# Two attention layers on eight cores: weight products in 128 rows, constant fillers, another order of jobs

**Profile.** How to read it: one execution, slowest core, us unless ns; L and a number is a source line. 1 busy time by engine, 2 the same in 40 slices (tenths; PEclk the granted TensorE clock), 3 DMA queues, 4 the chain that set the end, 5 groups by cost and what they waited for, 6 DMA issues and landing times.

```text
span 61.9 us, 1204 instructions; the slowest of 8 cores (57.7 to 61.9 us)
## 1 busy us (share of the span) xinstructions
PE 55.1 (89%) x464; PEld 41.7 (67%) x464; DVE 34.3 (55%) x85; ACT 32.7 (53%) x75; POOL 7.6 (12%) x18
## 2 busy tenths in 40 slices
PE   0999999998949999998999998699999999999920
PEld 0756547875537768886987874585878787888600
DVE  1024740469997910398572994916978696060330
ACT  0612227446157757948745707637149777978010
POOL 3931689500000000000000000000000000000000
PEclk9999999999999999999999999955899999999996
DMA  0580000000000000000000000000000000000010
GB/s 0 106 216 24 0 0 0 0 0 0 0 0 11 0 0 0 0 0 0 0 11 11 0 0 0 0 0 0 0 0 0 11 0 0 21 0 21 0 32 21
DMA packets 1202, 0.75 MB, mean 12 GB/s; under 512 B 651, under 2 KB 1163, under 8 KB 1196
## 3 DMA queue, kind: packets, MB, share of 16 engines
q1 hardware_dynamic: 1008, 0.52, 3.8%
q10 hardware_dynamic: 188, 0.14, 1.0%
HBM read 0.53 MB, written 0.13 MB: 11 GB/s over the span
## 4 chain that ended last, share of the span: by engine, by line
PE 86%; ACT 5%; DVE 3%; issue 1%; DVEq 0%
PE o_ps L311 39%; PE x_ps L311 22%; PE s_ps L311 16%; PE t_ps L311 9%; ACT g_st L311 2%; ACT ks L311 1%; ACT val L311 1%; ACT o_sb L311 1%; DVE g_st L311 1%; DVE kq L311 1%; DVE rec L311 1%; DVE zeros L311 0%; DVE out_sb L311 0%; DVEq L154 0%; DVE tok_st L311 0%
## 5 line engine op out<-in xcount | busy, mean ns | idle before, releaser
L311 ACT ACTIVATE probs<-x_ps 128x512 f32<-128x512 f32 x32 | 18.0, 596 | 7.0 <-PE x_ps L311 6.5
L311 DVE TENSOR_REDUCE neg_max<-s_ps 128x1 fp32r<-128x1024 f32 (+1 forms) x14 | 16.7, 1219 | 3.4 <-PE s_ps L311 3.3
L311 PE MATMUL o_ps<-probs,val 128*64 128x128 f32 x256 | 17.7, 281 | 0.0
L311 PEld LDWEIGHTS o_ps<-probs,val 128*64 128x64 f32 x256 | 13.9, 138 | 2.7 <-ACT probs L311 0.7
L311 PE MATMUL o_ps<-zeros 128*128 128x256 bf16 x39 | 8.8, 368 | 2.5 <-DVE zeros L311 1.5
L311 PEld LDWEIGHTS o_ps<-zeros 128*128 128x128 bf16 x39 | 4.3, 127 | 4.9 <-DVE zeros L311 1.5
L311 PE MATMUL x_ps<-qs,ks 128*128 128x256 f32 x32 | 6.7, 325 | 0.4 <-ACT ks L311 0.4
L311 PE MATMUL x_ps<-g_st,x_st 128*128 128x256 f32 x32 | 6.5, 305 | 0.0
L311 PEld LDWEIGHTS x_ps<-qs,ks 128*128 128x128 f32 x32 | 5.2, 208 | 1.6 <-DVE qs L311 0.5
L311 PE MATMUL s_ps<-ks,qs 128*128 128x512 f32 x16 | 6.0, 474 | 0.0
L311 DVE RECIPROCAL rec<-t_ps 128x2 f32<-128x2 f32 x6 | 1.0, 170 | 8.8 <-PE t_ps L311 8.7
(11 more groups left out here) (71 smaller groups left out, 51.1 us busy)
## 6 DMA issues: line engine op xcount, KB each, us to landing
pack_a<-pack_a_in SPq DMA_DIRECT2D x1, 128.5 KB, 3.1
xq<-xq_in SPq DMA_DIRECT2D x1, 128.0 KB, 3.1
out<-out_sb SPq DMA_DIRECT2D x4, 32.0 KB, 1.5
pack_t<-pack_t_in SPq DMA_DIRECT2D x1, 123.5 KB, 4.0
pack_w<-pack_w_in ACTq DMA_DIRECT2D x1, 77.0 KB
ident<-ident_in ACTq DMA_DIRECT2D x1, 64.0 KB, 3.1
```

What stands on the lines that cost most here:

```text
L311: made = operation(*operands, **options)
```

**Starting point.**

| what | before |
|---|---|
| time, median of 3 runs | 63.49 us (62.64 to 64.74) |
| the profiled execution, its own time | 63.44 us |
| its span on the slowest core | 61.9 us |
| spans of the 8 cores | 57.7 to 61.9 us |
| PE busy | 55.1 us (89%), 464 instructions |
| VectorE busy | 34.3 us (55%), 85 instructions |
| ScalarE busy | 32.7 us (53%), 75 instructions |
| GpSimd busy | 7.6 us (12%), 18 instructions |
| share of the chain that ended last | PE 86%, ACT 5%, DVE 3% |
| of it by tile | o_ps 39%, x_ps 22%, s_ps 16%, t_ps 9% |

**Task.**

```python
# x: (8, 32, 32, 32); per image N = 1024 tokens of C = 32 channels
def layer0(x):                      # scale = 32 ** -0.5, 8 groups, EPS 1e-3
    h = group_norm(x, gamma, beta)
    q, k, v = h @ wq + bq, h @ wk + bk, h @ wv + bv
    attn = softmax(einsum('bhwc,bHWc->bhwHW', q, k) * scale)   # over all 1024 keys
    return h + (attn @ v) @ wp + bp
def layer1(x):                      # d = 4
    q, k, v = x @ Wf + bf, x @ Wg + bg, x @ Wh + bh
    return gamma * (softmax(q @ k.T) @ v) + x
out = layer1(layer0(x))
```

**Change tried.** The product `P` and its copy by ScalarE are gone. The left weights come repeated over three blocks of columns, their bias column is worked out on VectorE (`mb`, `mr`), and `U` and `W` are formed in 128 rows directly; the rows of `pack_w` beyond 32 are set to zero on VectorE (`z0`, `z1`) and one row comes by a transfer of its own, issued after `z0`. Fillers read a constant in place of a tile of zeros, need no memset, and there are two kinds (`Z` writes `o_ps`, `Y` writes `t_ps`), some of them between the jobs. `V` computes up to 242 columns where it took 114. The lists are in another order: jobs follow one another more evenly, and `M0` stands before `S1.1`.

```diff
 PE_ORDER = (
-    "Z13 P Z1 N Z1 U Z2 W Z3 R0 R2 R1 R3 Z4 G0 V0 G1 Z2 S0.0 G2 S0.1 G3 Z7 G4 S1.0 V1 S1.1 M0 Z5 X0.0 X0.1 S2.0 "
-    "Z1 X0.2 S2.1 X0.3 O0.0 M1 M2 S3.0 X1.0 X1.1 O0.1 X1.2 S3.1 X1.3 T0 X2.0 O1.0 X2.1 X2.2 O1.1 M3 X2.3 T1 X3.0 "
-    "O2.0 K0 K1 O2.1 X3.1 S5.0 S4.0 X3.2 X3.3 O3.0 T2 O3.1 M4 M5 T3 X4.0 K2 K3 X5.0 S6.0 X4.1 X5.1 S7.0 O4.0 S8.0 "
-    "M6 M7 T4 S8.1 X6.0 X7.0 O5.0 X6.1 S9.0 M8 S9.1 X7.1 T5 X8.0 O6.0 X8.1 X8.2 T6 O7.0 M9 X8.3 O8.0 T7 X9.0 X9.1 "
-    "O8.1 X9.2 X9.3 O9.0 T8 O9.1 T9 "
+    "Z19 N Z5 U Z2 R0 R1 R3 Z1 W R2 G0 G1 Z7 S0.0 G2 V0 S0.1 Z6 S1.0 G3 V1 M0 S1.1 Y1 X0.0 X0.1 Z2 S2.0 X0.2 X0.3 "
+    "O0.0 M1 G4 O0.1 X1.0 S2.1 X1.1 T0 S3.0 X1.2 X1.3 O1.0 M2 K0 O1.1 X2.0 X2.1 T1 S3.1 X2.2 X2.3 O2.0 K1 M3 O2.1 "
+    "X3.0 X3.1 S4.0 T2 X3.2 S5.0 X3.3 O3.0 M4 O3.1 X4.0 K2 T3 Z5 X4.1 K3 Z3 M5 S6.0 S7.0 X5.0 O4.0 M6 X5.1 S8.0 "
+    "T4 X6.0 X6.1 S8.1 M7 O5.0 X7.0 S9.0 M8 S9.1 X7.1 T5 X8.0 O6.0 X8.1 X8.2 T6 O7.0 M9 X8.3 O8.0 T7 X9.0 X9.1 "
+    "O8.1 X9.2 X9.3 O9.0 T8 O9.1 Y3 T9 "
 ).split()
 DVE_ORDER = (
-    "Z bn ag msq nm sq ve lo G uh ul wl l0 l1 s0.0 l2 s0.1 l3 l4 s1.0 s1.1 s2.0 s2.1 e0 s3.0 f0 s3.1 h0 d0 y0 e1 "
...
+    "z0 z1 bn mb ag msq nm sq mr ve lo G uh ul l0 wl l1 s0.0 l2 s0.1 l3 s1.0 s1.1 s2.0 l4 s2.1 e0 f0 h0 y0 d0 "
...
         def _(act):
-            act.dma_start(pack_w[:, :], w_in).then_inc(w_loaded, 16)
+            act.dma_start(pack_w[0:C, :], w_in).then_inc(w_loaded, 16)
+            act.wait_ge(dve_done, dve_at("z0"))
+            act.dma_start(pack_w[C:W_ROWS, :], row_in).then_inc(row_loaded, 16)
             act.dma_start(ident[:, :], i_in).then_inc(i_loaded, 16)
...
-                elif kind == "p":
-
-                    q.wait_ge(w_loaded, 16)
-                    q.wait_ge(pe_done, pe_at("P"))
-                    q.run(nc.scalar.copy, wt("pr")[:, 0:GCOLS + C], t_ps[0:W_ROWS, 0:GCOLS + C]).then_inc(act_done, 1)
...
+            filler = nc.const_aps.tensor(1.0, [P, 256], BF16)
...
-                        q.run(nc.tensor.matmul, o_ps[0][:, 0:256], zeros[:, 0:P], zeros[:, :],
-                              start=True, stop=True)
+                        q.run(nc.tensor.matmul, bank[:, 0:256], filler[:, 0:P], filler, start=True, stop=True)
...
+                    q.wait_ge(dve_done, max(dve_at("mr"), dve_at("z1")))
+                    q.run(nc.tensor.matmul, single(s)[:, 0:GCOLS], wt("lq"), wt("rk"),
+                          start=True, stop=True).then_inc(pe_done, 1)
+                elif kind == "W":
...
+                    q.run(nc.tensor.matmul, single(s)[:, 0:C], wt("lv"), wt("rp"), start=True, stop=True)
+                    q.wait_ge(pool_done, pool_at("pr"))
+                    q.run(nc.tensor.matmul, single(s)[:, C:VB], wt("spread"), wt("consts"),
                           start=True, stop=True).then_inc(pe_done, 1)
...
                     for i in range(4):
-                        last = q.run(nc.tensor.matmul, single(s)[:, i * VB:(i + 1) * VB], x_st[:, cols(4 * j + i)],
-                                     w_st[:, GCOLS:WCOLS], start=True, stop=True)
+
+                        width = min(WCOLS, BANK - i * VB)
+                        last = q.run(nc.tensor.matmul, single(s)[:, i * VB:i * VB + width], x_st[:, cols(4 * j + i)],
+                                     w_st[:, 0:width], start=True, stop=True)
...
+                elif s == "mb":
...
+                    q.run(nc.vector.tensor_tensor, with_beta[:, :, :], mixed, beta, ALU.mult).then_inc(dve_done, 1)
+                elif s == "mr":
...
+                        last = q.run(nc.vector.tensor_reduce, wt(name)[0:C, STACK:BIAS_END],
+                                     with_beta[:, part:part + 1, :].to_broadcast([C, 2, W_ROWS]), AX, ALU.add)
```

More of the change, by code:

```diff
@@ L49 @@
 VB = C + 1 + TOK + 1
-WCOLS = GCOLS + VB
+WCOLS = VB + GCOLS
 TURN = TOK + 1
@@ L107 @@
 W_ROWS = C + 1
-W_COLS, W_WIDTH = columns((("lq", W_ROWS), ("rk", GCOLS), ("lv", W_ROWS), ("rp", C), ("pr", WCOLS), ("spread", ROWS),
-                           ("gamma1", 1)))
+CONSTS = TOK + 2
+W_COLS, W_WIDTH = columns((("lq", ROWS), ("lv", ROWS), ("rk", GCOLS), ("rp", C), ("spread", ROWS), ("consts", CONSTS),
+                           ("mixed", 2 * W_ROWS), ("beta", W_ROWS), ("gamma1", 1)))
 T_COLS, T_WIDTH = columns((("two", 2 * (TURN + 1)), ("one", TURN + 1), ("gamma1", 1)))
@@ L119 @@
 PE_ORDER = (
[5 rows of a table removed]
[5 rows of a table added]
 ).split()
 ACT_ORDER = (
[3 rows of a table removed]
[3 rows of a table added]
 ).split()
 DVE_ORDER = (
[3 rows of a table removed]
[3 rows of a table added]
 ).split()
 POOL_ORDER = (
-    "one half ones tok pr strip rstd ident turn one1 pad1 k0 q0 ks "
+    "one half ones tok strip rstd ident pr turn one1 pad1 k0 q0 ks "
 ).split()
@@ L144 @@
 O_KEPT = [s for s in ACT_ORDER if s[0] == "o"]
-COUNTED_PE = [s for s in PE_ORDER if s[0] != "Z"]
+COUNTED_PE = [s for s in PE_ORDER if s[0] not in "ZY"]
 def where(name):
@@ L150, in where, with attention_layers @@
     return int(a or 0), int(b or 0)
-def attention_layers(nc, x_in, a_in, i_in, w_in, t_in, out):
+def attention_layers(nc, x_in, a_in, i_in, w_in, row_in, t_in, out):
     with ExitStack() as ctx:
@@ L172, in attention_layers @@
         pack_a = sb("pack_a", [P, A_WIDTH])
-        pack_w = sb("pack_w", [W_ROWS, W_WIDTH])
+        pack_w = sb("pack_w", [P, W_WIDTH])
+        with_beta = sb("with_beta", [C, 2, W_ROWS])
         pack_t = sb("pack_t", [P, T_WIDTH])
@@ L177, in attention_layers @@
         strip_r = sb("strip_r", [P, P], F32R)
-        zeros = sb("zeros", [P, 256], BF16)
         half_pow = sb("half_pow", [P, 1])
@@ L210, in attention_layers @@
         w_loaded = sem("w_loaded")
+        row_loaded = sem("row_loaded")
         t_loaded = sem("t_loaded")
@@ L257, in single @@
             return {"R0": s_ps[0][:, 0:BANK], "R1": s_ps[0][:, BANK:2 * BANK], "R2": s_ps[1][:, 0:BANK],
-                    "R3": s_ps[1][:, BANK:2 * BANK], "P": t_ps[:, :], "N": x_ps[0][:, :], "U": x_ps[1][:, :],
+                    "R3": s_ps[1][:, BANK:2 * BANK], "N": x_ps[0][:, :], "U": x_ps[1][:, :],
                     "W": t_ps[:, :], "V0": t_ps[:, :], "V1": o_ps[0][:, :]}[s]
@@ L363, in _ @@
                     q.wait_ge(dve_done, dve_at("G"))
-                    q.run(nc.scalar.activation, w_st[:, GCOLS:WCOLS], single("W")[0:ROWS, 0:VB], ACT.Identity,
+                    q.run(nc.scalar.activation, w_st[:, 0:VB], single("W")[0:ROWS, 0:VB], ACT.Identity,
                           scale=g_scale[:, :]).then_inc(act_done, 1)
@@ L428, in _ @@
                 kind = s[0]
-                if kind == "Z":
-                    q.wait_ge(dve_done, dve_at("Z"))
+                if kind in "ZY":
                     before = PE_ORDER[:at]
-                    if "V1" in before:
-                        q.wait_ge(act_done, act_at("v1"))
+                    sums = [where(o)[0] for o in before if o[0] == "O"]
+                    turns = [where(o)[0] for o in before if o[0] == "T"]
+                    if kind == "Z":
+                        bank = o_ps[0]
+                        if sums:
+                            q.wait_ge(act_done, act_at(f"o{sums[-1]}"))
+                        elif "V1" in before:
+                            q.wait_ge(act_done, act_at("v1"))
+                    else:
+                        bank = t_ps
+                        if turns:
+                            q.wait_ge(dve_done, last_turn_read(turns[-1]))
+                        elif "V0" in before:
+                            q.wait_ge(act_done, act_at("v0"))
+                        elif "W" in before:
+                            q.wait_ge(dve_done, dve_at("wl"))
@@ L435, in _ @@
                     for _ in range(int(s[1:])):
-                        q.run(nc.tensor.matmul, o_ps[0][:, 0:256], zeros[:, 0:P], zeros[:, :],
-                              start=True, stop=True)
+                        q.run(nc.tensor.matmul, bank[:, 0:256], filler[:, 0:P], filler, start=True, stop=True)
                     continue
                 j, k = where(s)
-                if kind == "P":
-                    q.wait_ge(w_loaded, 16)
-                    q.run(nc.tensor.matmul, t_ps[0:W_ROWS, 0:GCOLS], wt("lq")[0:C, :], wt("rk")[0:C, :],
-                          start=True, stop=True)
-                    q.run(nc.tensor.matmul, t_ps[0:W_ROWS, GCOLS:GCOLS + C], wt("lv"), wt("rp"),
+                if kind == "N":
+                    q.wait_ge(a_loaded, 16)
+                    q.wait_ge(dve_done, dve_at("msq"))
+                    q.run(nc.tensor.matmul, single(s)[:, 0:2], avg, moments[:, :],
+                          start=True, stop=True).then_inc(pe_done, 1)
+                elif kind == "U":
+                    q.wait_ge(w_loaded, 16)
+                    q.wait_ge(row_loaded, 16)
+                    q.wait_ge(dve_done, max(dve_at("mr"), dve_at("z1")))
+                    q.run(nc.tensor.matmul, single(s)[:, 0:GCOLS], wt("lq"), wt("rk"),
```

(80 more changed lines are left out.)

**Effect.** New time over old: 0.931, so faster.

The changed kernel takes 58.75 us (median of 4 executions, 58.65 to 58.96) against 63.43 us (62.64 to 64.74) for the kernel before: a ratio of 0.931, 95% interval 0.922 to 0.940. The ratio and its interval are over the fast executions alone, without the 64.74 us of the kernel before, so it is not the quotient of the two medians, 0.926. The scatter went with the time: all executions of the changed kernel lie within 0.3 us, those of the kernel before within 2.1 us.

The account below looks back on a forecast made before the run. TensorE was taken to set the end, its rate differing between cores. Sum: 63.5 - 2.9 (rise) - 1.0 (order) - 1.3 (later drop) + 0.5 (fillers) + 0.8 (lagging core) = 59.6 us, range 57.8 to 61.8.

Parts of the forecast that it names:

- The rise, worth 2.9 us: TensorE's opening: 19 fillers without a memset wait bring most cores to full rate early, up to 2.9 us on slow ones.
- The product P and its copy leave ... I count that as nothing: Opening: P and its copy go, two VectorE reductions now stand ahead of the variance; counted as nothing.
- The later drop, 1.3 us: Core 3's later fall of the clock, rest of the 4.2 us between two spans; fillers in later waits save 1.3 us.
- The order of the maxima, 1.0 us: Opening: job 0's maxima turned before S1.1 rather than after it, so the first scores come about 1 us earlier.
- 0.5 us of fillers: TensorE's path: the 15 additional fillers partly fill real waits; about 0.5 us of them stays on the path.
- 0.8 us for a lagging core: Across the cores: one core that lags or drops its clock costs some 0.8 us.
- The strongest way to the other side: Opening: no core rises earlier, 15 more fillers add 3.6 us less 1.0 of reordering: 66.1 us; slower by over 2%: 0.04.

**Why the prediction was right, and which step of it missed.**

**The main cause.** TensorE has a lower rate (1.2 GHz) and a full one (2.4 GHz). The slowest core of before ran the opening, and later a second stretch, at the lower rate; in the changed kernel all eight cores run at the full rate from about 4 to 6.2 us on and keep it: clocks of 0.998 to 1.000, spans of 56.9 to 57.3 us. Since the time is that of the slowest of eight, it fell from 63.43 to 58.75 us. The prediction read this from two cores of one execution, 61.9 and 57.7 us with the same program, and gave 59.6 us, range 57.8 to 61.8.

**The rise, worth 2.9 us: right, but not by the fillers alone.** The prediction expected that most cores reach the full rate early, and put it down to 19 fillers (products whose result nobody reads) that wait for nothing. The size is borne out by the kernel before, where five of the eight cores still ran fillers at the lower rate at 11.4 us (two in 0.65 us). Three of them had no later fall and span 60.5 to 60.6 us, as core 7 here, against the 57.7 us of the core that rose early and held:

```profile
core 7: 60.6 us, clock 1.000
```

With 13 fillers at the start of the changed kernel the time is 61.91 us, so the 19 are needed. But the same 19 in the kernel before gave 62.99 us against 63.86, and with five more behind the statistics' product 64.21 us against 63.64: some cores missed the rise in the profiled executions, and in every execution some core spans over 61 us.

**The step that failed: "The product P and its copy leave ... I count that as nothing".** P, thin products over 32 or 33 rows with 33 rows of output, stood between the first fillers and the product of the group statistics (N), on cores that had not yet risen. Moving it behind the five fillers, in the kernel before with those fillers, took 64.21 to 62.51 us, and no core missed the rise in the profiled execution. The products in 128 rows, which the prediction gave no term, hold what was won: with 33 rows in the changed kernel all cores of the profiled execution rose, five of them fell back to 0.50 at about 9 us, and the time was 59.93 us. Without the five fillers behind the statistics' product, where TensorE otherwise idles up to 0.6 us, most cores fell back in the opening or rose late: 61.70 us. So the longer start, the fillers behind the statistics' product and the products in 128 rows were each needed, at 1.2 to 3.2 us. These prices cannot be added, since each is the loss of the slowest core. The other 16 fillers of the opening and the wider values were not taken out alone.

**The later drop, 1.3 us: right in kind.** The 1.3 us are what lies in the kernel before between a core that rose late (60.6 us) and the slowest one, which rose late and fell once more (61.9 us). With the fillers behind the opening taken out of the changed kernel, the clock falls on two cores in three of four executions, in the profiled one between 37 and 41 us (0.58 over that stretch on one core), right behind waits of TensorE on ScalarE and VectorE. The median is 60.81 us, 2.1 us more than with them; the execution in which no core fell took 59.11 us. With these fillers no core falls. Before, two cores of the profiled execution that rose early fell near 15 us too, right behind the 1.02 us in which TensorE waits for ScalarE's copy of the values, and again near 39 us; they span 60.3 us. The changed kernel has no such wait there.

**The order of the maxima, 1.0 us: too large.** With job 0's maxima turned behind the second scores of job 1, as before, the kernel takes 59.14 us, so the order is worth 0.39 us, a difference between two sessions, though their ranges (59.05 to 59.20 and 58.65 to 58.96 us) do not meet. The first scores start 0.69 us earlier than on the fast core of before (14.83 against 15.52 us), and not by the maxima alone: before, five fillers ahead of them waited 1.02 us for ScalarE's copy of the values, for which the prediction had no term. But what follows waits for VectorE: job 2's scores start at 15.99 us, right behind a maximum that ends at 15.95 us. At the end the slowest core is 0.4 us ahead of that fast core (57.3 against 57.7 us).

**What was charged against it, 0.5 us of fillers and 0.8 us for a lagging core: too much.** Cores that hold the clock without the later fillers span 56.7 to 57.2 us, with them 56.9 to 57.3, so about 0.1 us lies on the path. No core lags, and no run shows the 0.8 us. With these sizes, 63.4 - 2.9 - 0.4 - 1.3 + 0.1 is 58.9 us. The gain counted 0.6 us too high and the 1.2 us charged too much offset each other in part, so it is partly luck that the forecast lies only 0.85 us off.

**The strongest way to the other side**, 66.1 us with no earlier rise, did not come, but it was built in a mild form: fillers put into the kernel before without the rest gave 64.21 us, no gain.

**What to carry to other kernels.**

Compare the cores of one execution before looking for work to remove: where the same program ends 4 us apart, look for the first instruction of equal shape whose duration differs between them. Here a start made of fillers was only as good as its thinnest stretch: it took fillers on both sides of the first dependent product, no thin product between them, whole rows in the products behind it, and fillers in later waits too. Put one piece in alone and it may show nothing, as 19 fillers did here. With eight cores, judge by the slowest in several executions, since a cure that reached five of eight left the time nearly as it was (62.99 against 63.86 us).

**What the runs showed of the hardware.**

The column of the granted clock reads 1.00 in the opening of cores that plainly run at half rate: on core 3 of the kernel before it showed 1.00 up to 16 us, while four fillers took 0.97 us at 9.48 us. Here are a stretch from start to end, its us, the busy time of PE, PEld, DVE, ACT and POOL, then the clock, DMA share and GB/s:

```profile
8.00:10.00 2.00, 2.00 (x15) 1.09 (x15) 0.47 (x2) 0.86 (x3) 1.77 (x5) 1.00 0.00 0
```

Ahead of the first change of rate, only the durations told it here. After that, stretches show it well, as the 0.50 from 9 us on with products in 33 rows. The Trainium skill, "TensorE: Matmul & The Clock Gate", section "What's actually happening", has two states, 1.2 and 2.4 GHz. Granted clocks of 0.50 and 1.00, with means in between only where a stretch spans a change, agree.

The number of rows made a difference at the same columns: at the full rate the product for U took 0.48 us with 33 rows and 0.49 us with 128, and yet, with all else as in the changed kernel, cores fell back only with U and W in 33.

Values of 242 columns cost about what those of 114 did at the full rate: four products took 0.58 us, against 0.55 us before. Whether they help to hold the rate was not tried.
